# Attention kernel on one core: the split of the head weights and the copy of the turned outputs leave VectorE

### What is the reference?

```python
xn = layernorm(x)
q, k, v = split(xn @ w_qkv.T)                  # 16 heads of 64
q = q * cos + rotate_half(q) * sin + fenc      # the same for k
attn = softmax(q @ k.T * 64 ** -0.5)
s = (attn @ v) @ w_out.T + b_out               # over all heads
g = silu(routed_mlp(xn) + shared_mlp(xn))
out = x + s * g
```

### What was edited?

The split of the next head's weights leaves VectorE. ScalarE scales `w_in` in place and copies it to f16 `w_hi` (at sl 27, after the step's exponentials), and GpSimd subtracts for `w_lo` (at sl 28). The first head's weights stay on VectorE. The copy of the turned outputs to `ot_sb` goes from VectorE to ScalarE, behind the exponentials of its step, and is counted by a semaphore of its own, `ot_copied`. Since VectorE no longer counts these items in `aux_free`, every wait on that count subtracts the turned outputs before it (`on_dve`).

```diff
+def on_dve(k):
+    return k - TURNED[k]            # TURNED[k]: turn_o items among the first k
...
-                    pe.wait_ge(aux_free, aux_before(k))
+                    pe.wait_ge(aux_free, on_dve(aux_before(k)))
+                    if ORDER[aux_before(k) - 1][0] == "turn_o":
+                        pe.wait_ge(ot_copied, TURNED[aux_before(k)])
...
-                    pe.wait_ge(aux_free, turned)
+                    pe.wait_ge(ot_copied, TURNED[turned])
...
+            def high_weights(hn):                                  # ScalarE
+                act.wait_ge(w_loaded, DMA * (hn + 1))
+                act.wait_ge(v_high, NV * hn)
+                nc.scalar.activation(w_in[:], w_in[:], ACT.Identity, scale=wmax[:, 3:4]).then_inc(w_scaled, 1)
+                act.wait_ge(w_scaled, hn)
+                nc.scalar.activation(w_hi[:], w_in[:], ACT.Copy).then_inc(w_high, 1)
...
+            def copy_turned(k):                                    # ScalarE
+                act.wait_ge(aux_ready, k + 1)
+                nc.scalar.activation(ot_sb[:], aux_bank(k), ACT.Copy).then_inc(ot_copied, 1)
...
                         exp_step(L + LEAD, g, sums)
                     elif sums:
                         sums()
+                    for it in items(U, s, last):
+                        if it[0] == "turn_o":
+                            copy_turned(k)
+                        k += 1
...
+                    if sl == SPLIT_AT and not last:
+                        high_weights(U // NQ + 2 + 2 * g)
...
-                elif kind == "turn_o":                             # VectorE
-                    V.tensor_copy(ot_sb[:], src).then_inc(aux_free, 1)
...
-                    if sl == SPLIT_AT and not last:                # VectorE
-                        split_weights(hn + 1)
...
+            def low_weights(hn):                                   # GpSimd
+                pool.wait_ge(w_high, hn + 1)
+                G.tensor_tensor(w_lo[:], w_in[:], w_hi[:], ALU.subtract).then_inc(w_split, 1)
...
+                    if sl == SPLIT_AT + 1 and not last:            # GpSimd
+                        low_weights(hn + 1)
```

More of the change, by code:

```diff
@@ L114, with order @@
 FIRST = PRE.index(("turn_max", 0)) + 4
+def order():
+    out = list(PRE)
+    for s in range(STEPS):
+        out += items(0, s, False)
+    for g in range(PAIRS):
+        for U in range(1, UNITS + (g < PAIRS - 1)):
+            for s in range(STEPS):
+                out += items(U, s, g == PAIRS - 1)
+    return out + [("turn_o", NQ - 1), ("out_proj", NQ - 1)]
+ORDER = order()
+TURNED = [0]
+for _item in ORDER:
+    TURNED.append(TURNED[-1] + (_item[0] == "turn_o"))
+def on_dve(k):
+    return k - TURNED[k]
 def program(nc, x, w_head, wqkv_all, wf, bf, four, cos, sin, w_out, b_out, rw, rb, w1, b1, w2, b2, sb2,
@@ L241, in program @@
         gate_sil, gate_turned, gate_done = sem("gate_sil"), sem("gate_turned"), sem("gate_done")
-        w_loaded, w_high, w_split = sem("w_loaded"), sem("w_high"), sem("w_split")
+        w_loaded, w_scaled, w_high, w_split = sem("w_loaded"), sem("w_scaled"), sem("w_high"), sem("w_split")
         wo_loaded = sem("wo_loaded")
-        aux_ready, aux_free = sem("aux_ready"), sem("aux_free")
+        aux_ready, aux_free, ot_copied = sem("aux_ready"), sem("aux_free"), sem("ot_copied")
         v_high = sem("v_high")
@@ L308, in swap @@
             def swap(c, consumed):
-                sp.wait_ge(aux_free, consumed)
+                sp.wait_ge(aux_free, on_dve(consumed))
                 for h in range(2):
@@ L741, in take_sums, with unit @@
                 nc.scalar.activation(o_raw[:, (U - 1) % 2, :, :], ps_o[:, :, 0:OW], ACT.Copy).then_inc(acc_copied, 1)
-            def unit(U, g, last):
+            def copy_turned(k):
+                act.wait_ge(aux_ready, k + 1)
+                nc.scalar.activation(ot_sb[:], aux_bank(k), ACT.Copy).then_inc(ot_copied, 1)
+            def unit(U, g, k, last):
                 for s in range(STEPS):
@@ L754, in unit @@
                         high_part(ADD_AT.index(sl - 1), U // NQ + 1 + 2 * g, False)
+                    if sl == SPLIT_AT and not last:
+                        high_weights(U // NQ + 2 + 2 * g)
+                return k
+            high_weights(1)
             for L in range(LEAD):
                 exp_step(L, 0)
-            unit(0, 0, False)
+            k = len(PRE)
+            k = unit(0, 0, k, False)
             for g in range(PAIRS - 1):
                 for U in range(1, UNITS + 1):
-                    unit(U, g, False)
+                    k = unit(U, g, k, False)
             for U in range(1, UNITS):
-                unit(U, PAIRS - 1, True)
+                k = unit(U, PAIRS - 1, k, True)
+            copy_turned(k)
         @block.vector
@@ L850, in _, with split_weights @@
                 V.tensor_tensor(cw[E:, t], ps_h[E:, c % 2, 1, :], cw[E:, t].bitcast(F32), ALU.subtract).then_inc(cw_ready, 1)
-            def split_weights(hn):
-                dve.wait_ge(w_loaded, DMA * (hn + 1))
+            def split_weights():
+                dve.wait_ge(w_loaded, DMA)
                 V.tensor_scalar(w_hi[:], w_in[:], wmax[:, 3:4], None, ALU.mult).then_inc(w_high, 1)
-                dve.wait_ge(w_high, hn + 1)
+                dve.wait_ge(w_high, 1)
                 V.scalar_tensor_tensor(out=w_lo[:], in0=w_in[:], scalar=wmax[:, 3:4], in1=w_hi[:],
@@ L862, in aux @@
                 src = aux_bank(k)
+                if kind == "turn_o":
+                    return
                 dve.wait_ge(aux_ready, k + 1)
@@ L890, in aux @@
                     V.tensor_tensor(v_sb[vpar][:, t, VW - DH:VW], src, v_sb[vpar][:, t, 0:DH], ALU.subtract).then_inc(aux_free, 1)
-                elif kind == "turn_o":
-                    V.tensor_copy(ot_sb[:], src).then_inc(aux_free, 1)
-                else:
+                elif kind == "out_proj":
                     t = slice(QT * it[1], QT * it[1] + QT)
@@ L943, in _ @@
             link(V.tensor_scalar(fenc[:], fenc[:], rope_scale[:, 1:2], None, ALU.mult))
-            split_weights(0)
+            split_weights()
             def routed_chunk(t):
@@ L965, in combine_max @@
             def combine_max(U, g, k):
-                dve.wait_ge(aux_free, k)
+                dve.wait_ge(aux_free, on_dve(k))
                 V.tensor_reduce(max_n[:, U % 2, 0:QT], max_p[:, U % 2, :, :], AX.X, ALU.max, negate=True).then_inc(max_ready, 1)
@@ L1024, in _ @@
             low_probs(1, 0)
-            split_weights(1)
             k = len(PRE)
@@ L1125, in _ @@
             k = len(PRE)
+            low_weights(1)
             for L in range(LEAD - 1):
```

### Where does the old version spend its time?

How to read it: one execution, slowest core, us unless ns; L and a number is a source line. 1 busy time by engine, 2 the same in 40 slices (tenths; PEclk the granted TensorE clock), 3 DMA queues, 4 the chain that set the end, 5 groups by cost and what they waited for, 6 DMA issues and landing times.

```text
span 1443.8 us, 42094 instructions
## 1 busy us (share of the span) xinstructions
PE 1366.8 (95%) x17520; PEld 901.5 (62%) x17520; DVE 1292.4 (90%) x2324; ACT 1147.9 (80%) x1784; POOL 1106.9 (77%) x978
## 2 busy tenths in 40 slices
PE   7879968999999999999999999999999999999997
PEld 5658733666666666666665666566666666666665
DVE  6859878999999999999999999999999999999894
ACT  3724314988899888988898889888988899888986
POOL 2657753979697978888788879787979797969766
PEclk9989977999999999999999999999999999999998
DMA  7000020202030302020121212120202030303101
GB/s 248 3 0 1 15 62 15 65 16 63 9 70 9 68 7 61 21 59 21 36 45 31 48 26 56 24 56 17 65 17 63 11 70 10 70 4 67 39 2 30
DMA packets 45902, 57.94 MB, mean 40 GB/s; under 512 B 10960, under 2 KB 30064, under 8 KB 44912
## 3 DMA queue, kind: packets, MB, share of 16 engines
q1 hardware_dynamic: 45712, 55.25, 16.2%
HBM read 12.09 MB, written 1.05 MB: 9 GB/s over the span
## 4 chain that ended last, share of the span: by engine, by line
PE 63%; DVE 22%; POOL 5%; issue 4%; ACT 3%; DMA 2%; SPq 1%; DVEq 0%
PE ps_s L566 11%; PE ps_s L567 11%; PE ps_a L402 10%; DVE max_p L866 8%; PE ps_o L592 6%; PE ps_o L593 6%; PE ps_o L590 6%; DVE pl L972 3%; DVE turn L881 2%; DVE turn L883 2%; PE ps_a L425 2%; POOL pl L1095 2%; ACT ph L725 2%; DMA swapped<-turn 1%; DVE w_lo L857 1%
## 5 line engine op out<-in xcount | busy, mean ns | idle before, releaser
L1095 POOL TENSOR_TENSOR pl<-pf,ph 128x512 f16<-128x512 f32 x640 | 732.2, 1160 | 231.4 <-ACT pf L733 229.8
L866 DVE TENSOR_REDUCE max_p<-ps_a 128x1 f32<-128x512 f32 x1024 | 685.8, 682 | 52.8 <-PE ps_a L402 42.2
L725 ACT ACTIVATE ph<-ps_s 128x1024 f16<-128x1024 f32 x512 | 526.8, 1029 | 128.0 <-PE ps_s L567 123.9
L592 PE MATMUL ps_o<-v,ph 128*128 128x64 f16 x4096 | 448.6, 193 | 0.0
L590 PE MATMUL ps_o<-v,ph 128*128 128x65 f16 x4096 | 448.0, 192 | 0.6 <-POOL pl L1095 0.5
L593 PE MATMUL ps_o<-v,pl 128*128 128x65 f16 x4096 | 446.8, 192 | 0.0
L590 PEld LDWEIGHTS ps_o<-v,ph 128*128 128x128 f16 x4096 | 379.8, 96 | 67.7 <-ACT o_raw L741 0.6
L592 PEld LDWEIGHTS ps_o<-v,ph 128*128 128x128 f16 x4096 | 375.9, 96 | 69.7
L566 PE MATMUL ps_s<-qm,km 128*128 128x512 f16 x1024 | 388.8, 380 | 25.1 <-DVE pl L972 23.2
L402 PE MATMUL ps_a<-km,qm 128*128 128x512 f16 x1024 | 392.5, 385 | 5.6 <-DMA km<-qk_hi 3.7
L567 PE MATMUL ps_s<-qm,km 66*128 66x512 f16 x1024 | 390.3, 381 | 0.0
(11 more groups left out here) (149 smaller groups left out, 1489.8 us busy)
## 6 DMA issues: line engine op xcount, KB each, us to landing
swapped<-turn SPq DMA_DIRECT2D x256, 64.0 KB, 2.1
qm<-qk_hi SPq DMA_DIRECT2D x30, 128.0 KB, 2.4
km<-qk_hi SPq DMA_DIRECT2D x30, 128.0 KB, 2.4
qm<-qk_hi SPq DMA_DIRECT2D x60, 64.0 KB, 2.0
km<-qk_hi SPq DMA_DIRECT2D x60, 64.0 KB, 2.0
w_sb<-w SPq DMA_DIRECT2D x2, 1280.0 KB, 7.2
qm<-max_r SPq DMA_DIRECT2D x128, 1.0 KB
qm<-qk_lo SPq DMA_DIRECT2D x15, 128.0 KB, 2.4
```

The source lines that it names most:

```text
L592: mm(dst[:, 0:DH], ph[:, L % 4, c], v_sb[a][:, kt, VW - DH:VW], start=False, stop=False, skip_group_check=True)
L725: nc.scalar.activation(ph[:, L % 4, :].rearrange("p (i q) -> p i q", i=2), ps_s[:, L % 2, :, :], ACT.Exp, scale=SCALE)\
L866: V.tensor_reduce(max_p[:, U % 2, qt, kc:kc + 1], src, AX.X, ALU.max).then_inc(aux_free, 1)
L1095: G.tensor_tensor(pl[:, L % 4, c], pf[:, n % PF, :], ph[:, L % 4, c], ALU.subtract).then_inc(pl_pool, 1)
```

### How long did it take before?

| | before |
|---|---|
| time, median of 3 runs | 1446.76 us (1446.25 to 1447.71) |
| profiled execution, its time / its span | 1445.59 us / 1443.8 us |
| TensorE (PE) busy | 1366.8 us, 95% |
| VectorE (DVE) busy | 1292.4 us, 90% |
| ScalarE (ACT) busy | 1147.9 us, 80% |
| GpSimd (POOL) busy | 1106.9 us, 77% |
| chain that ended last, by engine | PE 63%, DVE 22%, POOL 5%, issue 4%, ACT 3% |

### What did the forecast say?

TensorE was taken to set the end except where VectorE falls behind, as at the weight split. Terms 16 + 4 + 0.5 - 3, about 17 us less, gave 1430 us, between 1415 and 1444.

### Did it help?

Faster: a run takes 0.7% less time than it did.

The change takes the kernel from 1446.76 to 1436.87 us, medians of five runs each: a ratio of 0.993 (95% interval 0.9909 to 0.9951), or 7 to 13 us less. The profiled execution of after took 1436.87 us, its span is 1435.1 us.

What follows compares the result with a forecast made beforehand.

Steps and rivals of the forecast that it cites:

- The split's stall: At the weight split in the heads: TensorE stalls 1.1 us behind VectorE; 15 splits moved off give about 16 us.
- the reading of the chain: Three steps around the split take 7.67 us where three plain ones would take 6.09, so 1.58 us are lost.
- 1.58 less something: Around the split: of 1.58 us lost, some is the small transpose of the maxima, leaving a 1.1 us stall.
- The turned outputs: Between the projections, one copy per pair lies on VectorE's chain; moving it gives 7 times 0.6, about 4 us.
- The last copy: At the kernel's end: it no longer queues behind VectorE's closing arithmetic, giving some 0.5 us.
- What ScalarE gives back: Around splits and copies in the heads: the work added to ScalarE costs about 3 us of the gain.
- The two passes: ScalarE's scaling and copy of the weights over 192 columns at each split: estimated at 0.7 us together.
- the other outcome considered: At splits and copies, ScalarE's in-order queue delays exponentials: 1466 us at worst, 1455 more likely; chance of slower 0.08.
- the main term: The split of the weights in the heads: 15 stalls of 1.1 us removed, about 16 us.

### Why was the prediction right in direction and too large?

The main cause of the gain is that the stall is gone which VectorE's split of the weights left in one step of each head (sl 29, two steps behind the split). That step took 2.83 us in a pair's first head and 2.51 in its second, and takes 2.03 us since ScalarE and GpSimd split: 9.0 us over 14 heads, and 1.0 us more in the first steps of head 0, where a fifteenth split was done. With the split alone moved the kernel took 1439.5 us, 8.0 less than the 1447.5 of before beside it; with the copies of the turned outputs alone moved it took 1447.1, no change that these runs resolve.

**The split's stall: right place, wrong size.** The forecast was 1.1 us for each of 15 splits, 16 us; it is 0.80 or 0.49 us in the heads, and 10 us with head 0. The step that failed is the reading of the chain: it took 7.67 us, from 1203.39 to 1211.06, for three whole steps and set 6.09 us of plain steps against it. But a step has two pairs of score products, and the row at 1211.06 is a second one. It follows the first of its step (1209.62) by 0.65 us even when nothing holds it. Step sl 26, inside the stretch, is also 2.34 us long in both kernels, 0.31 more than a plain one, for it makes the small transpose of the maxima. 7.67 less 6.09, 0.65 and 0.31 leaves 0.62, which is the idle time that the row of that product names. The stretch itself is short by 0.17: the chain gives the product at its start at 1203.39, the timeline at 1203.22, while both give the one that had waited at 1211.06. By the timeline it is 7.84 us, and 0.79 is left. The guess of 1.1 for "1.58 less something" should have been worked out from two rows for the same product; at 0.80 each, 15 splits would have made 12 us. The other 2 are the second heads, for which the forecast took over a first head's stretch. There the step before sl 29 is 0.47 us longer, by the four transposes of the turned outputs, and only 0.49 us of stall is left; that VectorE catches up in this time is argued from the lengths of the steps.

**The split was dear on VectorE because it waited for GpSimd.** Its two instructions, for the high and the low half, took 0.85 and 1.23 us in the heads, and 0.32 and 0.42 us in the MLP, where GpSimd had nothing under way from 105 to 109 us:

```profile
L855 DVE TENSOR_SCALAR w_hi<-w_in,wmax x16: 320/852/862, 107.2 to 1283.5; 128x192 f16<-128x192 f32 x16
...
L857 DVE SCALAR_TENSOR_TENSOR w_lo<-w_in,wmax,w_hi x16: 419/1233/1246, 107.6 to 1284.4; 128x192 f16<-128x192 f32 x16
```

These are the two instructions by tile (ns min/median/max): 2.1 us instead of 0.74. The Trainium skill, "SBUF — State Buffer", section "SBUF: two separate sides", says that VectorE and GpSimd share a port pair, which whichever starts first holds for its whole instruction while the other is blocked, and that on VectorE's side this concerns instructions with two SBUF inputs or in its two-port modes. The trace agrees. At the start of head 0, GpSimd and then VectorE:

```profile
237.76 1.15 POOL L1095 TENSOR_TENSOR pl<-pf,ph 128x512 f16<-128x512 f32 x1 [1.60 <-ACT pf L733]
```

```profile
238.19 0.83 DVE L855 TENSOR_SCALAR w_hi<-w_in,wmax 128x192 f16<-128x192 f32 x1
239.06 0.42 DVE L857 SCALAR_TENSOR_TENSOR w_lo<-w_in,wmax,w_hi 128x192 f16<-128x192 f32 x1
```

The first instruction ended at 239.02, just behind the GpSimd instruction that ran until 238.91; the second had none beside it and took 0.42 us, as in the MLP. In all 15 splits of the attention the first instruction ended 0.11 to 0.12 us behind a GpSimd instruction, and in the 14 others the second one ended 0.21 to 0.22 us behind one. The same work took 0.45 and 0.36 us on ScalarE, the same each of 15 times, and 0.55 us on GpSimd.

**The turned outputs: the forecast 4 us were not there.** It counted the one copy in each pair that falls between the projections, because VectorE is on the chain in that stretch. But the copy stands behind the low half that TensorE waits for in its step, and TensorE spends 0.47 us on the transposes that the copy belongs to. VectorE and then TensorE before, behind such a copy in head 14:

```profile
1306.77 0.67 DVE L892 COPY ot_sb<-ps_a 128x512 f32<-128x512 f32 x1
...
1307.97 0.67 DVE L972 TENSOR_TENSOR pl<-ps_s,ph 128x512 f16<-128x512 f32 x1
```

```profile
1309.05 0.38 PE L566 MATMUL ps_s<-qm,km 128*128 128x512 f16 x1
```

The next low half is done at 1308.64, and the scores that need it start 0.41 us later, without a wait. With the copies alone moved, no step of heads 0 to 14 became shorter but those that vary from run to run, and with each copy done twice on VectorE only 0.25 and 0.18 of the 0.6 us came through in these heads, at 14 places. The last copy was to give 0.5 us: TensorE's idle time ahead of the last output product fell from 1.20 to 0.98 us, 0.2.

**What ScalarE gives back: 3 us forecast, 1.4 measured.** The two passes were put at 0.7 us and took 0.81. They do not delay TensorE at the split itself. They run along a ScalarE without idle time until the next head, and cost 0.20 us in the step that is numbered sl 2, where VectorE is busy with the projections, in 7 heads. With the splits in the heads left out, exactly this 1.4 us came back in the steps, and nothing else but in those that vary, so the rest of the forecast had not been eaten by the added work; that kernel's time, 1438.4 us against 1436.9, doesn't resolve so little. The copies on ScalarE cost 0.3 us in the last head and nothing in the steps of the others. That ScalarE's queue would make the kernel slower, the other outcome considered, did not come about.

The sum as it was: 10.0 for the split, 0 for the inner copies, 0.2 for the last, less 1.4 and 0.3, about 8.5 us; the runs gave 7 to 13 us. The rest of the two profiles' difference lies in steps that vary and in falls of the granted clock, and nearly cancels here.

### What carries over to other kernels?

Before a wait is priced, compare the same instruction of two iterations, and take from the stretch what the iteration does in any case: here a part of a step counted as stall, and a first head's stall taken for a second head's too, made the main term 60% too large. An engine on the chain is not late everywhere in that stretch: what counts is whether the moved instruction stands ahead of the one that the bottleneck waits for, and how long that result lies before it is used. Work added to an engine without idle time travels on, and is paid at the next place where somebody waits for that engine, not where it was put.

### What did the runs show of the hardware?

A small instruction of VectorE on SBUF operands can cost nearly three times its time beside a GpSimd stream (0.32 and 0.42 us became 0.85 and 1.23 in the kernel before), while its reads from PSUM with one SBUF operand, the subtraction for `pl`, kept to 0.67 to 0.69 us in all 384 cases.

The profile of after lost 1.3 us in head 15 at sl 17 and 18, where the granted clock of TensorE fell to its lower level, 1.2 GHz, at 1395.8 us and rose again at 1399.2; TensorE had stood waiting behind VectorE's closing arithmetic just before. Two score products in the chain there, of after:

```profile
1397.10 0.43 PE ps_s L591
1397.52 0.43 PE ps_s L592
```

A score product takes 0.43 us there and 0.22 at 2.4 GHz. The profile of before shows no such fall in head 15, nor does that of the split alone; that of the kernel before with each copy done twice shows one, from 1407.2 to 1410.6 us, and loses 1.3 us in the same two steps. So it is not put down to the change.
